# The router's columns moved onto the shared experts' gate and up products, and all shared pairs moved to the head of both expert loops

## What was changed

- `router`, with its banks and its waits, is gone. The gate and up product of a shared pair is 264 columns wide in place of 256, the router's eight columns behind the others, each tile in a bank of its own, and `route` reads the eight columns there, ahead of `hidden`.
- `routes` is gone. What it did for pair r is spread over the steps of the loop: turning the next pair but one, splitting it, ranking, placing.
- All eight shared pairs stand at the head of both loops.
- The scaling of rows is spread over steps by `STAGE_AT`.

```diff
+STAGE_AT = {2: range(0, 4), 6: range(4, 8), 7: range(8, 12), 8: range(12, 14), 9: range(14, 16)}
 def jobs(f):
     q = [("slot", k) for k in range(len(SLOTS[f]))]
     d = [("shared", k) for k in range(SHP)]
-    if f:
-        return d[:4] + q + d[4:]
-    return d[:4] + [job for k in range(4) for job in q[2 * k:2 * k + 2] + d[4 + k:5 + k]] + q[8:]
+    return d + q
...
         def turn_bank(F, r):
-            return r % 2 if F is FFN[0] else 5 + r % 2
-        def router_bank(F, r):
-            return 6 + r % 2 if F is FFN[0] else 4 + 3 * (r % 2)
+            return r % 2 if F is FFN[0] or r >= 2 else 5 + r
+        def shared_bank(r, j):
+            return 2 + 4 * (r % 2) + j
...
         def _(act):
             def tanh_top(F, b):
-                act.wait_ge(F.route, 4 * (RANK_AT[b] + 1))
+                act.wait_ge(F.ranked, 4 * b + 1)
...
             def steps(f):
                 for i in range(end + 3):
-                    if f == 0 and i < 2:
-                        split_hi(7 + i)
+                    if f == 0 and i < E:
+                        split_hi(i + 1)
                     if i < end:
                         silu(F, i)
+                    if i in (0, 1):
+                        normal(F, 2 + i)
                     if 1 <= i <= end:
                         h_hi(F, i - 1)
-                    if i == 0:
-                        tanh_top(F, 2)
-                    if i < 2:
-                        for t in (8 + 2 * i, 9 + 2 * i):
-                            stage_rows(f, t)
-                    if i in (2, 3):
-                        for t in (8 + 2 * i, 9 + 2 * i):
-                            stage_rows(f, t)
+                    if i - 1 in RANK_AT:
+                        tanh_top(F, RANK_AT.index(i - 1))
+                    for t in STAGE_AT.get(i, ()):
+                        stage_rows(f, t)
+                    if i + 2 < SHP:
+                        r_hi(F, i + 2)
...
         def _(dve):
             def route(F, d):
-                dve.wait_ge(F.router, r + 1)
                 for j in range(2):
-                    dve.max(top[:, 2 * r + j, :], bank[router_bank(F, r)][:, j * E:(j + 1) * E]).then_inc(F.route, 1)
+                    dve.max(top[:, 2 * d + j, :], bank[shared_bank(d, j)][:, CG:CG + E]).then_inc(F.route, 1)
...
             def hidden(F, i):
+                if job(F, i)[0] is not None:
+                    route(F, job(F, i)[0])
...
             def steps(f):
                 for i in range(end + 2):
-                    if f == 0 and i < 2:
-                        split_lo(7 + i)
+                    if f == 0 and i < E:
+                        split_lo(i + 1)
+                    if f == 0 and i == 0:
+                        ln_stats(F, 3)
                     if i < end:
                         hidden(F, i)
+                    if i in RANK_AT:
+                        rank(F, RANK_AT.index(i))
                     if 1 <= i <= end:
                         h_lo(F, i - 1)
-                    if i == 1:
-                        place(F, 2)
+                    if i - 1 in RANK_AT:
+                        place(F, RANK_AT.index(i - 1))
+                    if i + 2 < SHP:
+                        r_lo(F, i + 2)
...
         def _(pe):
-            def router(F, r):
-                for j in range(2):
-                    for k in range(KD):
-                        ins = product(bank[router_bank(F, r)][:, j * E:(j + 1) * E], (keptT[0][r][:, j, k, :], keptT[1][r][:, j, k, :]),
-                                      (w1h[:, k, CG:CG + E], w1l[:, k, CG:CG + E]), k == 0, k == KD - 1)
-                ins.then_inc(F.router, 1)
             def prefix(F, b):
                 pe.wait_ge(F.ranked, 4 * (b + 1))
+                if b:
+                    pe.wait_ge(F.shared, RANK_AT[b] - 1)
...
             def gate_up(F, i, of):
-                if q is not None:
+                if q is None:
+                    pe.wait_ge(F.kept, d + 1)
+                else:
                     pe.wait_ge(F.xlo, q + 1)
                 for j in range(n):
-                    cols = slice(0, CG) if q is None else bass.ds(of[j] + CG + E, CG)
+                    to = bank[2 + i % 2][:, j * CG:j * CG + CG] if q is not None else bank[shared_bank(d, j)][:, 0:CG + E]
+                    cols = slice(0, CG + E) if q is None else bass.ds(of[j] + CG + E, CG)
...
             def down(F, i, of):
+                if i + 1 in RANK_AT:
+                    pe.wait_ge(F.read, RANK_AT.index(i + 1) + 1)
...
             def steps(f):
                 for i in range(end + 2):
                     if i < end:
                         gate_up(F, i, q if q is None else [of[q, j] for j in range(n)])
-                    if i == 0:
-                        prefix(F, 2)
+                    if i - 1 in RANK_AT:
+                        prefix(F, RANK_AT.index(i - 1))
                     if 1 <= i <= end:
                         h_turn(F, i - 1)
+                    if i + 2 < SHP:
+                        r_turn(F, i + 2)
...
-            router(FFN[1], 0)
-            reuse(2, None, None)
-            r_turn(FFN[1], 2)
             y_turn(T - 1)
-            router(FFN[1], 1)
-            r_turn(FFN[1], 3)
             o_mm(T - 1)
-            routes(FFN[1])
-            for b in (0, 1, 3):
+            for b in (2, 3, 4, 7):
                 reuse(b, None, None)
             steps(1)
```

More of the change, by code:

```diff
@@ L349, in gate_up_part @@
         def gate_up_part(F, i, half):
-            n = pair_size(F, i)
+            n, d = pair_size(F, i), job(F, i)[0]
+            if d is not None:
+                b = shared_bank(d, 0)
+                return n, banks[:, b:b + 2, half * I:half * I + I]
             return n, bank[2 + i % 2][:].rearrange("p (j c n) -> p j c n", j=2, c=2)[:, 0:n, half, :]
@@ L875, in scan_part, with lead @@
                     conv_silu(0, 4)
-            def routes(f):
+            def lead(f):
                 F = FFN[f]
[L880 to L898, removed]
-                                stage_rows(f, t)
+                normal(F, 0)
+                split_hi(0)
+                r_hi(F, 0)
+                normal(F, 1)
+                r_hi(F, 1)
             def steps(f):
@@ L930, in steps @@
                         scan_part(i - SSD_AT - 2)
-            routes(0)
+            lead(0)
             steps(0)
@@ L989, in _ @@
             y_hi(T - 1)
-            routes(1)
             steps(1)
@@ L1031, in r_lo, with route @@
                                   ALU.subtract).then_inc(F.kept, 1)
-            def route(F, r):
-                dve.wait_ge(F.router, r + 1)
-                first = SPLIT[0][batch_of(2 * r)][0]
+            def route(F, d):
+                first = SPLIT[0][batch_of(2 * d)][0]
                 for j in range(2):
-                    dve.max(top[:, 2 * r + j, :], bank[router_bank(F, r)][:, j * E:(j + 1) * E]).then_inc(F.route, 1)
+                    dve.max(top[:, 2 * d + j, :], bank[shared_bank(d, j)][:, CG:CG + E]).then_inc(F.route, 1)
                 for j in range(2):
-                    dve.wait_ge(F.route, 4 * r + j + 1)
-                    dve.max_index(topi[:, 2 * r + j - first, :], top[:, 2 * r + j, :], bank[router_bank(F, r)][:, j * E:(j + 1) * E]).then_inc(F.route, 1)
+                    dve.wait_ge(F.route, 4 * d + j + 1)
+                    dve.max_index(topi[:, 2 * d + j - first, :], top[:, 2 * d + j, :], bank[shared_bank(d, j)][:, CG:CG + E]).then_inc(F.route, 1)
             def x_lo(F, q):
@@ L1100, in place @@
                 dve.wait_ge(F.prefix, b + 1)
-                dve.tensor_copy(r, bank[router_bank(F, RANK_AT[b])][:, 0:(nt + 1) * E].rearrange("p (e t) -> p e t", t=nt + 1)).then_inc(F.read, 1)
+                dve.tensor_copy(r, bank[5][:, 0:(nt + 1) * E].rearrange("p (e t) -> p e t", t=nt + 1)).then_inc(F.read, 1)
                 dve.wait_ge(F.read, b + 1)
@@ L1336, in add_rows, with lead @@
                 dve.tensor_tensor(x[:, t, :], x[:, t, :], yt[f][t][:, 1, :], ALU.add).then_inc(F.total, 1)
-            def routes(f):
+            def lead(f):
                 F = FFN[f]
[L1341 to L1361, removed]
+                ln_stats(F, 0)
+                dve.wait_ge(consts_in, 3)
+                ln_stats(F, 1)
+                split_lo(0)
+                r_lo(F, 0)
+                ln_stats(F, 2)
+                r_lo(F, 1)
             def steps(f):
@@ L1461, in _ @@
             y_lo(T - 1)
-            route(FFN[1], 0)
             add_ssd(T - 1)
             ln_stats(FFN[1], 3)
-            routes(1)
             steps(1)
@@ L1491, in r_turn @@
                     pe.wait_ge(F.kept, r - 1)
-                elif F is FFN[1]:
+                if F is FFN[1] and r < 4:
                     reuse(turn_bank(F, r), None, None)
@@ L1498, in r_turn @@
                 ins.then_inc(F.rT, 1)
-            def router(F, r):
[L1502 to L1508, removed]
-                for j in range(2):
```

(19 more changed lines are left out.)

## The computation

```python
def _ffn(hidden, router_w, gate_up_w, down_w, shared_gate_w, shared_up_w, shared_down_w):
    x = hidden.reshape(-1, 256)
    shared = silu(x @ shared_gate_w) * (x @ shared_up_w) @ shared_down_w
    logits = x @ router_w                                   # 8 experts
    top_val, top_idx = top_k(logits, 2)
    probs = zeros_like(logits).at[arange(T)[:, None], top_idx].set(sigmoid(top_val))
    xin = probs.T[:, :, None] * x[None]
    gate, up = split(einsum('etd,edf->etf', xin, gate_up_w), 2)
    expert_out = einsum('eti,eid->etd', silu(gate) * up, down_w)
    return shared + expert_out.sum(axis=0)

x = x + 0.5 * _ffn(layernorm(x), ...)
x = x + state_space(layernorm(x), ...)                      # projection, convolution, scan, output projection
x = x + 0.5 * _ffn(layernorm(x), ...)
```

## The kernel as it stood

| | before |
|---|---|
| time, median of 3 runs (lowest to highest) | 533.49 us (532.54 to 534.12) |
| the profiled execution: its time, its span | 532.73 us, 530.9 us |
| PE busy | 448.7 us, 85%, 2960 instructions |
| DVE busy | 363.4 us, 68%, 906 instructions |
| ACT busy | 285.2 us, 54%, 623 instructions |
| POOL busy | 279.0 us, 53%, 307 instructions |
| chain that ended last | PE 58%, DVE 24%, issue 6%, ACT 5%, POOL 4%, DMA 2% |

### One profiled run, no edit

One profiled execution on the slowest core, in us unless ns is written; L12 is line 12 of the kernel. 1 busy time (PEld: TensorE's weight loads), 2 busy tenths in 40 slices (PEclk: granted clock), 3 DMA queues, 4 the chain that ended last, 5 costly groups with the idle time before them and its releaser, 6 DMA issues.

```text
span 530.9 us, 9835 instructions
## 1 busy us (share of the span) xinstructions
PE 448.7 (85%) x2960; PEld 406.1 (76%) x2960; DVE 363.4 (68%) x906; ACT 285.2 (54%) x623; POOL 279.0 (53%) x307
## 2 busy tenths in 40 slices
PE   1979999999997386999799999886688999999920
PEld 1869999998985275788688887764678899999920
DVE  4656755767587869689868998867445565557462
ACT  4655656766865126474556586325343856666500
POOL 6467760050175867386448659866242771503742
PEclk9999999999997577799779999988555899999985
DMA  8967585684354211000000000000012467777743
GB/s 276 384 215 248 170 250 151 191 257 146 111 164 135 40 20 22 0 1 2 1 1 1 1 2 0 1 2 1 1 48 90 149 209 241 234 222 213 214 119 111
DMA packets 54241, 61.63 MB, mean 116 GB/s; under 512 B 6064, under 2 KB 50352, under 8 KB 54192
## 3 DMA queue, kind: packets, MB, share of 16 engines
q1 hardware_dynamic: 32384, 30.19, 18.0%
q0 software_dynamic: 6912, 16.79, 11.2%
q10 hardware_dynamic: 14896, 14.03, 8.4%
HBM read 29.67 MB, written 31.33 MB: 115 GB/s over the span
## 4 chain that ended last, share of the span: by engine, by line
PE 58%; DVE 24%; issue 6%; ACT 5%; POOL 4%; DMA 2%; POOLq 0%; ACTq 0%; DVEq 0%
PE bank L1475 15%; PE bank L1476 13%; PE bank L1477 13%; DVE M L1266 5%; PE bank L1537 4%; PE bank L1686 3%; PE bank L1561 3%; DVE arena L1236 2%; DVE bc L1236 1%; DMA arena<-solved,pos 1%; PE bank L1701 1%; DVE x L1334 1%; ACT arena L742 1%; DVE x L1336 1%; DVE dtq L1191 1%
## 5 line engine op out<-in xcount | busy, mean ns | idle before, releaser
L495 POOL DMA_INDIRECT arena<-solved,pos x40 | 38.7, 968 | 72.0 <-DMA solved<-dtxD 36.0
L1058 DVE TENSOR_TENSOR M<-bank,dtxD 128x256 f32<-128x256 f32 (+1 forms) x72 | 29.6, 412 | 56.1 <-ACT dtxD L681 56.0
L1475 PE MATMUL bank<-w1h,rh 128*128 x212 | 60.4, 285 | 1.4 <-issue 1.2
L1477 PE MATMUL bank<-w1h,rl 128*128 x212 | 59.7, 281 | 0.0
L1476 PE MATMUL bank<-w1l,rh 128*128 x212 | 59.6, 281 | 0.0
L681 ACT ACTIVATE dtxD<-bank 128x256 f32<-128x256 f32 (+1 forms) x72 | 27.0, 375 | 55.9 <-PE bank L1477 55.5
L1475 PE MATMUL bank<-w2h,yTh 128*128 (+1 forms) x138 | 45.5, 330 | 3.7 <-DVE x L1071 2.6
L1236 DVE SCALAR_TENSOR_TENSOR arena<-bank,cw,arena 128x510 f32<-128x510 f32 (+2 forms) x48 | 35.7, 746 | 11.3 <-ACT arena L767 10.2
L1266 DVE TENSOR_TENSOR M<-M,cbm 128x512 f32<-128x512 f32 x32 | 42.1, 1356 | 1.7 <-ACT M L823 1.7
L1047 DVE TENSOR_TENSOR rl<-bank,rh 128x512 fp32r<-128x512 f32 (+1 forms) x56 | 37.1, 662 | 8.4 <-ACT rh L701 6.2
L1475 PEld LDWEIGHTS bank<-w1h,rh 128*128 128x128 f32 x212 | 39.8, 188 | 2.9 <-issue 2.7
(11 more groups left out here) (210 smaller groups left out, 1497.5 us busy)
## 6 DMA issues: line engine op xcount, KB each, us to landing
M<-sent SPq DMA_DIRECT2D x50, 256.0 KB, 3.2
solved<-dtxD ACTq DMA_DIRECT2D x50, 256.0 KB, 2.6
sent<-zero SPq DMA_DIRECT2D x2, 1920.0 KB, 10.3
sent<-zero SPq DMA_DIRECT2D x1, 2944.0 KB, 12.5
x<-u_dram SPq DMA_DIRECT2D x4, 512.0 KB, 5.5
arena<-wg_up_dram SPq DMA_DIRECT2D x8, 256.0 KB, 4.9
out_dram<-x SPq DMA_DIRECT2D x16, 128.0 KB, 2.1
arena<-w_in_t_dram SPq DMA_DIRECT2D x4, 264.0 KB, 3.6
```

The source lines that it names most:

```text
L495: pool.indirect_dma_start(out=yt[f][t][:, k, :], **rows).then_inc(gathered[t % 8], 16)
L1475: pe.matmul(out_ap, lhs[0], rhs[0], start=first, stop=False)
L1477: return pe.matmul(out_ap, lhs[1], rhs[0], start=False, stop=last)
```

## A guess before measuring

It took the head of each feed-forward part, where routing runs alone, and the end of the second to matter: 17 + 4 + 6 = 27 us off 533.5 gives 506.5, set to 508 us for waits between head steps, range 499 to 521.

## Timing with the edit

Change in run time: -4.1%.

| | before | changed |
|---|---|---|
| time, median (lowest to highest) | 533.01 us of 4 runs (527.6 to 534.12) | 511.05 us of 4 runs (506.45 to 511.22) |
| the profiled execution: its time, its span | 532.73 us, 530.9 us | 511.17 us, 509.4 us |

The ratio is 0.9586, with a 95% interval of 0.9502 to 0.9671: the changed kernel is faster, by 22 us at the medians. One kernel spreads by up to 10 us from execution to execution (the kernel before, over the three series of this document: 523.62 to 534.12 us), so a few microseconds between two medians are uncertain.

The account below looks back on a forecast made before the run.

Parts of the forecast that it names:

- the length of a head step: Head of each feed-forward part: routing, ranking, transposes and one shared pair together, estimated at 5 us a step.
- the term of the second part: Second feed-forward part: head from near 379 to near 419, ninth pair near 442 instead of 446.35, 4 us gained.
- the term of the first part: First feed-forward part: head ends near 56, ninth slot pair comes at about 79 instead of 96.18, 17 us gained.
- that of the end: End of the second part: last gathers follow the slots at once, without the 6.06 us wait for VectorE; 6 us gained.
- Dropping the router's products: Heads of both parts: 8-column products go, shared products take their place; eight extra columns on 256 cost a few per cent.
- The forecast's sum for the sends: First part, ninth pair's rows: sixteen indirect sends of 1.25 us each, started near 46, so about 79.
- The forecast's way to the other side: Head steps as chains through four in-order engines, 8 us each: 554 us in all; chance of slower 0.04.

## Looking back

### Why the prediction came true, and where its terms were off

Forecast were 508 us, in a range of 499 to 521; measured 511.05. The direction, the size, the length of a head step and the term of the second part held; the term of the first part was too large by 5.7 us and that of the end by 1.6. The three stages that the forecast added up to 27 us gave 19.5 in the profiled execution. Another 2.0 us came from code that nobody touched, so it is partly luck that the total lies this near.

**The main cause.** Routing ran as a stage of its own: transposes, splits, router products, ranking and placing, one pair of tiles after another, each waiting for the other engines. The change runs the shared expert's products inside this chain. With the merged loop, but the router's 8-column products put back as products of their own, the kernel took 514.63 us: some 18 of the 22 us are there without letting the columns ride. Riding on the wider product is worth the other 3.6 us (5.3 against a second measurement of the changed kernel, 509.33 us), a size that lies within the spread of the executions. The order of the jobs alone gave 532.04 us, beside 532.3 us of before, within the spread of either: all shared pairs at the head cost 11.7 us ahead of the second part's slots and gave back 5.9 at the end. On this evidence the order pays only where the merged loop takes these pairs into its waits. Two things were not tried apart from the merging: the spread of the row scaling, some of which the loop needs, and TensorE's clock. In the stand-alone rounds nearly all products started 0.21 us apart, in the merged head most of them 0.12; how much of the gain is due to that stays open.

**Dropping the router's products.** The forecast said that the change drops them and fills their place, and did not say which of the two pays. It is the second. With two thirds of these products taken out of the old, stand-alone rounds (27 us of TensorE by the distance of their starts) the kernel took 517.04 us beside 528.15 us: 11 us. In the merged loop the full set costs 3.6 us; there most of these products start 0.11 us apart, and they take about 21 us of TensorE in place of 40. Dropping and merging hide largely the same time, so they do not add up. An engine's busy time is worth what it is in its stage.

**Five microseconds a head step.** A step has one `hidden`, VectorE's product of a job. From the first to the ninth of the first part it was (57.75 - 18.56) / 8 = 4.9 us, and in the second part 4.75 us (4.5 in the second measurement). This held.

**The first part: 17 us forecast, 11.3 us measured.** This term was mis-sized. The step that failed is that the eight slot pairs behind the head would run at 2.7 us each, with only the sends (GpSimd's writes of rows into their slots) to wait for, so that the ninth comes at 79; it came at 84.86. The sends were not what it waited for: the last of the sixteen that bring its rows started at 68.89, and the ninth pair's rows were transposed in order, ten microseconds later. The slot pairs took 27.1 us in place of 21.6, and the first of them alone 6.7: placing and row scaling of the third batch of tiles (tiles 12 to 15) fall among them. In the changed kernel, timeline of DVE, the first and the last instruction of placing that batch and the split that follows:

```profile
59.63 0.19 DVE L1088 COPY before<-bank 128x40 f32<-128x40 f32 x1
...
62.26 0.16 DVE L1116 TENSOR_SCALAR which<-which_f 1x15 int32<-1x15 f32 x1
63.21 0.69 DVE L1032 TENSOR_TENSOR rl<-bank,rh 128x512 fp32r<-128x512 f32 x1 [0.79 <-ACT rh L703]
```

and timeline of ACT, the first row scaled for it and the split of the next slots:

```profile
60.99 0.51 ACT L743 ACTIVATE yz<-arena,prob 128x256 f32<-128x256 f32 x1 [1.64 <-DVE prob L1099]
...
62.60 0.57 ACT L703 ACTIVATE rh<-bank 128x512 fp32r<-128x512 f32 x1
63.77 0.38 ACT L683 ACTIVATE dtxD<-bank 128x256 f32<-128x256 f32 x1 [0.60 <-PE bank L1454]
```

ScalarE waits 1.64 us for placing, then scales, and only then splits the rows that the next slot product needs; VectorE's half of the split waits in turn. With half of the row scaling left out this first pair took 5.85 us in place of 6.67, and the kernel 504.72 us, 6.3 us less than the changed kernel: the scaling is part of it. How the rest is shared between placing and TensorE's products of that step, which start 0.21 us apart there, was not measured.

The forecast's sum for the sends is not complete either: sixteen of 1.25 us from 46 on end at 66, and nothing in it accounts for the 13 us up to 79. They began at 49.86, and they are the next limit: with half of the scaling left out TensorE waited 1.54 us for sent rows just ahead of the ninth pair's products, and that pair came at 81.88.

**The second part: 4 us forecast, 3.8 us measured** up to the ninth slot pair (6.3 in the second measurement of the changed kernel). The forecast named the sends as what holds it; the pairs ran into the same third batch, 26.3 us for eight, the first of them alone 6.6.

**The tail: 6 us forecast, 4.4 us measured.** The shared pairs behind the slots did hold the last gathers, by 6.06 us. With them gone GpSimd sets the tail: 24 gathers, most of them 1.25 us apart, start from 469.94 to 499.62. The forecast did not count that the gathers of the second batch of tiles last beyond the slots, whose last `hidden` starts at 478.94.

**The middle**, state-space code that nobody touched, was 2.0 us shorter in the profiled execution. That is within what it does by itself: 200.6 to 206.9 us.

**The forecast's way to the other side**, 8 us a head step, did not come: two steps with placing and four tiles of scaling took 8 us (27.17 to 35.17, 46.08 to 54.12), the other six 3 to 5.7 us.

### What to carry to other kernels

A stage that is a chain between engines is a place to put independent work; ask what fits into its waits before asking how to shorten its products. Price an operation in the stage where it runs: router products cost about half their TensorE time in stand-alone rounds (11 of 27 us by the medians, 14 by the stages), and 3.6 to 5.3 of about 21 us in the merged loop. When work is moved to the head of an in-order loop, count also the next batch's housekeeping that now falls among the steps behind it, and see which engine takes over the end.

### What the runs showed of the hardware

TensorE's clock was part of what changed. The stand-alone rounds of the second part, by windows of the kernel before (us, PE, PEld, DVE, ACT and POOL busy, granted clock, DMA share, GB/s), below the same view of its first part:

```profile
13.00:48.00 35.00, 29.61 (x133) 27.81 (x134) 22.53 (x106) 18.50 (x41) 20.62 (x32) 1.00 0.84 282
384.00:410.00 26.00, 21.68 (x97) 20.28 (x98) 12.33 (x67) 9.60 (x22) 7.92 (x9) 0.50 0.22 71
```

In the second part the granted clock was 0.50 of 2.4 GHz through these rounds; in the merged head of the changed kernel it was 0.84. How much of the gain is due to the clock was not isolated. It rose in the kernel before only at 414.6, where the starts go from 0.21 to 0.12 us apart; TensorE had had no gap since 407.25.

The granted clock of the first part can't be taken as it stands. The kernel before shows 1.00 from 13 to 48, yet its 8-column products start 0.21 us apart there, as they do at 0.50 in the second part, and its 256-column ones at 55.75, where 1.00 is recorded as well:

```profile
13.18 0.35 PE L1476 MATMUL bank<-w1l,wih 128*128 128x8 f32 x1
13.39 0.35 PE L1477 MATMUL bank<-w1h,wil 128*128 128x8 f32 x1
...
55.75 0.41 PE L1475 MATMUL bank<-w1h,wih 128*128 128x256 f32 x1
55.96 0.41 PE L1476 MATMUL bank<-w1l,wih 128*128 128x256 f32 x1
```

The distance of the starts is the better witness: 0.21 us goes with 0.50 recorded in the second part (384 to 410), the 1.2 GHz level, and 0.12 us with 1.00 (416 to 420), the 2.4 GHz level. The Trainium skill, page "TensorE: Matmul & The Clock Gate", section "Seeing it yourself", warns that the recorded clock events have been seen to be unreliable; this trace agrees, with 1.00 recorded over starts 0.21 us apart.

An 8-column product took as long as a 256-column one: 0.21 us apart at the lower clock, 0.11 against 0.12 us at the higher, as here in the changed kernel with 256 columns:

```profile
53.44 0.28 PE L1453 MATMUL bank<-w2l,yTh 128*128 128x256 f32 x1
53.56 0.28 PE L1454 MATMUL bank<-w2h,yTl 128*128 128x256 f32 x1
```

A 264-column product took 0.22 us at the lower clock and 0.12 at the higher. So eight columns cost next to nothing on a wider product, and the time of a whole product on their own.
